# Two-layer attention and experts: turned contexts, weights and key tables put into the dead rows of Y during the expert slots, and a reordered rotary fill

**Trace summary.** How to read it: one execution, slowest core, us unless ns; L and a number is a source line. 1 busy time by engine, 2 the same in 40 slices (tenths; PEclk the granted TensorE clock), 3 DMA queues, 4 the chain that set the end, 5 groups by cost and what they waited for, 6 DMA issues and landing times. The chain is left out here.

```text
span 1401.5 us, 27155 instructions
## 1 busy us (share of the span) xinstructions
PE 1219.7 (87%) x8465; PEld 973.2 (69%) x8520; DVE 769.8 (55%) x2825; ACT 560.6 (40%) x1350; POOL 500.7 (36%) x895
## 2 busy tenths in 40 slices
PE   4699999999998999898999999656687878689996
PEld 3466667777755888788888898533455655589995
DVE  4687777777783487842412121147788876533331
ACT  2265565666665332233333333111354546133331
POOL 3334354454524244420000000256765543433331
PEclk9799999999999999999999999865799999799999
DMA  4776785756520950111111111356364597511110
GB/s 118 163 169 189 198 205 156 162 155 152 145 63 11 356 195 31 42 58 35 36 34 36 34 38 32 85 131 149 99 146 105 85 279 230 180 33 43 41 34 6
DMA packets 126580, 156.16 MB, mean 111 GB/s; under 512 B 19531, under 2 KB 112089, under 8 KB 121564
## 3 DMA queue, kind: packets, MB, share of 16 engines
q1 hardware_dynamic: 116648, 127.14, 35.2%
q0 software_dynamic: 9792, 27.30, 6.3%
HBM read 104.43 MB, written 52.32 MB: 112 GB/s over the span
## 5 line engine op out<-in xcount | busy, mean ns | idle before, releaser
L764 DVE CUSTOM_DVE_ANT_0 att_masked_scores<-att_S,Bm 128x256 bf16<-128x256 f32 x512 | 192.5, 419 | 69.4 <-PE att_S L508 55.4
L645 ACT ACTIVATE att_PT<-att_T 128x512 f32<-128x512 f32 x256 | 151.4, 595 | 93.6 <-PE att_T L527 84.8
L2437 ACT ACTIVATE moe_hT<-moe_H,moe_b 128x128 f32<-128x128 f32 x312 | 89.0, 369 | 194.9 <-PE moe_H L2350 193.6
L2350 PE MATMUL moe_H<-moe_aT,ff_w 128*128 128x128 f32 x1248 | 146.2, 275 | 8.4 <-DVE ff_w L2644 8.4
L2350 PEld LDWEIGHTS moe_H<-moe_aT,ff_w 128*128 128x128 f32 x1248 | 145.1, 192 | 11.7 <-DVE ff_w L2644 9.9
L2362 PE MATMUL moe_Z<-moe_W,moe_hT 128*128 x624 | 142.5, 381 | 0.8 <-DVE moe_z L2651 0.8
L1624 POOL DMA_INDIRECT L_W<-yd,dest x32 | 31.3, 977 | 278.4 <-POOLq L52 269.9
L2362 PEld LDWEIGHTS moe_Z<-moe_W,moe_hT 128*128 128x128 f32 x624 | 115.4, 190 | 15.5 <-issue 1.2
L2651 DVE TENSOR_TENSOR moe_z<-moe_Z,moe_b 128x256 f32<-128x256 f32 x39 | 16.5, 424 | 199.5 <-PE moe_Z L2362 199.5
L508 PE MATMUL att_S<-L_KS,L_QS 96*128 96x256 bf16 x512 | 99.3, 276 | 19.6 <-DMA L_KS<-att_k_dram 14.5
L527 PE MATMUL att_T<-L_QS,L_KS 99*128 99x256 bf16 x512 | 98.7, 273 | 4.8 <-issue 2.3
(11 more groups left out here) (465 smaller groups left out, 2385.5 us busy)
## 6 DMA issues: line engine op xcount, KB each, us to landing
moe_W<-in_L_ffn_W SPq DMA_DIRECT2D x16, 1024.0 KB, 13.7
xd<-zero SPq DMA_DIRECT2D x12, 1280.0 KB
L_W<-in_L_ffn_W POOLq DMA_DIRECT2D x12, 1024.0 KB, 15.3
att_q_dram<-att_pq SPq DMA_DIRECT2D x16, 384.0 KB
att_k_dram<-att_pk SPq DMA_DIRECT2D x16, 384.0 KB
L_QS<-att_q_dram SPq DMA_DIRECT2D x16, 384.0 KB
L_KS<-att_k_dram SPq DMA_DIRECT2D x16, 384.0 KB
moe_xs<-xd SPq DMA_DIRECT2D x39, 128.0 KB
```

The costliest lines, as they stand in the source:

```text
L645: nc.scalar.activation(PT[:, h % 8, :], bankT[h % 2][:, :], ACT.Exp).then_inc(exp_done, 1)
L764: ins = nc.vector.tensor_tensor_reduce(masked_scores[:, h % 2, u, :], bankS[h % 2][:, u * SEQ:(u + 1) * SEQ], masks[m // B][0][:, u * SEQ: ...
L2350: ins = nc.tensor.matmul(bankH[half][:, f * P:(f + 1) * P], w1s[:, cc, g * P:(g + 1) * P], xT[:, s % 2, cc * P:(cc + 1) * P], start=(cc == ...
L2437: ins = nc.scalar.activation(eT[:, s % 2, g * P:(g + 1) * P], bankH[half][:, f * P:(f + 1) * P], ACT.Relu, bias=b1[:, bass.ds(e * NF + g, 1)])
```

**Old kernel.**

| what | before |
|---|---|
| median of three runs | 1403.33 us |
| profiled execution, its own time | 1403.39 us |
| span of the profile | 1401.5 us |
| granted clock of PE, mean | 0.945 |
| PE busy | 1219.7 us (87%) |
| DVE busy | 769.8 us (55%) |
| ACT busy | 560.6 us (40%) |
| POOL busy | 500.7 us (36%) |
| DMA, mean over the span | 111 GB/s |

**Reference program.**

```python
x = x + tanh(g_xattn[0]) * L0_xattn(layernorm(x), ctx_1024, ...)   # self-attention, cross attention to ctx, feed-forward
x = x + tanh(g_ffn[0])   * L0_ffn(layernorm(x), ...)               # top 2 of 8 experts
x = x + tanh(g_xattn[1]) * L1_xattn(layernorm(x), ctx_1024, ...)   # the rotary stage
x = x + tanh(g_ffn[1])   * L1_ffn(layernorm(x), ...)               # top 1 of 8 experts

def L1_xattn(x, context, context_mask, Wq, bq, Wkv, bkv, Wo, bo):
    q = x @ Wq + bq
    k, v = split(context @ Wkv + bkv)
    q, k = rotary(heads(q)), rotary(heads(k))                      # 16 heads of 16
    scores = where(context_mask, q @ k.T * SCALE, -inf)
    return merge(softmax(scores) @ heads(v)) @ Wo + bo
```

**Modification.** During the cross attention, SyncE also writes each turned context to DRAM. In the expert block, one of eight tiles of 256 KB (three weight matrices, two key tables, three turned contexts) is loaded into the rows of Y after each late slot's row load. The rotary block reads them from there; it has no turning of contexts on PE and no copy of them on ACT. Its query tables are loaded once the first gather has landed. The first two sequences' inverse roots come closer together in POOL's list, and DVE takes keys and values 0 ahead of the sums. The load of the key mask `mcu`, and DVE's cast of it, move to after `stack(2, 1)` and ahead of `maxima(0, 0)`. Contexts 3 to 7 are loaded turned. Lines that begin with # name the place.

```diff
# attention_pipeline
+            def keep_context(m):
+                sp.wait_ge(*taken("c", m))
+                sp.dma_start(turned_ctx[m - B], flat(cT[:, :, :])).then_inc(ctx_kept, 16)
...
+                if has(b + 3) and cross(b + 3):
+                    keep_context(b + 3)
...
# banks of the rotary stage
-FILL = ("c", 0), ("k", 0), ("v", 0), ("x", 0), ("q", 0), ("c", 1), ("k", 1), ("v", 1), ("x", 1), ("q", 1), ("c", 2), ("k", 2), ("v", 2)
-LAST_FILL = {2: (("x", 2),), 5: (("q", 2),), 9: (("m", 0),), 12: (("x", 3),), 14: (("c", 3),)}
+FILL = ("k", 0), ("v", 0), ("x", 0), ("q", 0), ("k", 1), ("v", 1), ("x", 1), ("q", 1), ("k", 2), ("v", 2)
+LAST_FILL = {2: (("x", 2),), 5: (("q", 2),), 9: (("m", 0),), 12: (("x", 3),)}
...
# rotary_memory
+            "C": contexts + [by_chunk(part(("W1", "W2")[m // 4], 0, m % 4)) for m in range(ENTRY_CONTEXTS, B)],
+            "tables": {"cosk": entered["cosk"], "sink": entered["sink"], **{k: by_chunk(part("W1", 1, i)) for i, k in enumerate(tables)}},
+            "xn": [by_chunk(part("W2", 1, i)) for i in range(2)],
...
# load_rotary and load_rotary_tables
-    load_context_of(sp, mem, 0)
-    matrix("wk", mem["k_in"])
     columns("bk", mem["k_in"])
-    table("cosk", mem["k_in"])
-    table("sink", mem["k_in"])
-    matrix("wv", mem["v_in"])
     row("bv", mem["v_in"])
-    sp.dma_start(mem["mcu"][:, :], mem["keys"].rearrange("b (u p) -> p (b u)", p=P), allow_slow_non_contiguous=True).then_inc(mem["v_in"], 16)
-    matrix("wq", mem["q_in"])
-    columns("bq", mem["q_in"])
-    table("cosq", mem["q_in"])
-    table("sinq", mem["q_in"])
-    load_context_of(sp, mem, 1)
-    load_context_of(sp, mem, 2)
+
+
+def load_rotary_tables(sp, mem):
+
+    w, w_in = mem["w"], mem["w_in"]
+    for k in ("cosq", "sinq"):
+        sp.dma_start(mem["tables"][k][:, :, :], mem["tables_in"][k].rearrange("(c p) t -> p c t", p=P)).then_inc(mem["q_in"], 16)
+    sp.dma_start(w["bq"][:, :], w_in["bq"].rearrange("(c p) -> p c", p=P), allow_slow_non_contiguous=True).then_inc(mem["q_in"], 16)
     for k, rows in (("KS", mem["stack_rows"][0:3, :]), ("QS", mem["stack_rows"][1:4, :])):
...
# rotary_and_experts: sync queue
             load_rotary(sp, mem)
+            sp.wait_ge(gathered[0], 16 * NU * TOP)
+            load_rotary_tables(sp, mem)
...
             spread_parts(2, 1)
             stack(2, 1)
+            sp.dma_start(mem["mcu"][:, :], mem["keys"].rearrange("b (u p) -> p (b u)", p=P), allow_slow_non_contiguous=True).then_inc(kept_raw, 16)
             load_rest(sp, mem)
...
# tensor engine
+                product("k", m, w["wk"], C[m])
...
-            turn_context(0)
-            keys(0)
-            project_values(0)
-            turn_rows(0)
-            queries(0)
-            turn_context(1)
-            keys(1)
-            project_values(1)
-            turn_rows(1)
-            queries(1)
-            turn_context(2)
+            for m in range(2):
+                keys(m)
+                project_values(m)
+                turn_rows(m)
+                queries(m)
...
# scalar engine
-            bring_context(0)
             bring_rows(0)
             split(0, 1)
-            bring_context(1)
             split(0, 0)
             bring_rows(1)
             split(1, 1)
-            bring_context(2)
             split(1, 0)
             split(2, 1)
             bring_rows(2)
             split(2, 0)
             bring_rows(3)
-            bring_context(3)
...
# gpsimd
             gather(1)
             input_roots(0)
             parts(0, 1)
+            input_roots(1)
             parts(0, 0)
-            input_roots(1)
             gather(2)
...
# vector engine
+            dve.wait_ge(mem["k_in"], 16)
+            turned_keys(0)
+            dve.wait_ge(mem["v_in"], 16)
+            value_rows(0)
             sum_rows(0)
             input_moments(0)
-            dve.wait_ge(mem["k_in"], 16 * 4)
-            turned_keys(0)
+            sum_rows(1)
             input_norm(0)
-            dve.wait_ge(mem["v_in"], 16 * 3)
-            nc.vector.tensor_copy(mcf[:, :], mem["mcu"][:, :]).then_inc(kept_in, 1)
-            value_rows(0)
-            sum_rows(1)
             input_moments(1)
-            dve.wait_ge(mem["q_in"], 16 * 4)
+            dve.wait_ge(mem["q_in"], 16 * 3)
...
             input_moments(2)
+            dve.wait_ge(kept_raw, 16)
+            nc.vector.tensor_copy(mcf[:, :], mem["mcu"][:, :]).then_inc(kept_in, 1)
             for h in range(H // 2):
                 maxima(0, h)
...
# feed_forward_and_experts: sync queue, and new functions
+def entry_places(Y):
+
+    at = lambda i: Y[:, i * NU:(i + 1) * NU, :]
+    return [at(n) for n in range(ENTRY_CONTEXTS)], {k: at(ENTRY_CONTEXTS + i) for i, k in enumerate(ENTRY)}
+
+
+def load_entry(sp, Y, entry, entered, i):
+
+    contexts, places = entry_places(Y)
+    if i < len(ENTRY):
+        sp.dma_start(places[ENTRY[i]], entry[ENTRY[i]].rearrange("(c p) n -> p c n", p=P)).then_inc(entered, 16)
+    else:
+        n = i - len(ENTRY)
+        sp.dma_start(contexts[n], entry["contexts"][n].rearrange("p (c t) -> p c t", c=NC)).then_inc(entered, 16)
...
+                if s == EARLY_SLOTS:
+                    sp.wait_ge(r_turned, B)
+                if 0 <= s - EARLY_SLOTS < ENTRY_CONTEXTS + len(ENTRY):
+                    load_entry(sp, Y, entry, entered, s - EARLY_SLOTS)
```

More of the change, by code:

```diff
@@ L335, in load_context, with attention_pipeline @@
     sp.dma_start(mem["C"][:, :, :], mem["ctx_in"].rearrange("b (u p) d -> p (b u) d", p=P)).then_inc(mem["c_in"], 16)
-def attention_pipeline(nc, tag, c, mem, X, Y, cross, masks, fills, keys_out, loads, ff):
+def attention_pipeline(nc, tag, c, mem, X, Y, cross, masks, fills, keys_out, loads, ff, turned_ctx):
     layers = len(mem["layers"])
@@ L393, in attention_pipeline @@
         normed, gained, y_done, x_normed = sem("normed"), sem("gained"), sem("y_done"), sem("x_normed")
-        filled0 = sem("filled0")
+        filled0, ctx_kept = sem("filled0"), sem("ctx_kept")
         N_W, N_O = 6, 4
@@ L445, in _ @@
             sp.wait_ge(filled0, 16 * (len(fills) + 1))
+            sp.wait_ge(ctx_kept, 16 * B)
         @block.tensor
@@ L612, in bring_context @@
                 act.wait_ge(*full("c", m))
+                if m > B:
+                    act.wait_ge(ctx_kept, 16 * (m - B))
                 nc.scalar.activation(flat(cT[:, :, :]), bank_of("c", m)[:, :], ACT.Copy).then_inc(emptied("c", m), 1)
@@ L875, in rotary_tasks @@
     more = LAST_BEAT.get(h, ()) if b == B - 1 else ()
-    units = [(k, QUADS * b + d if k == "o" else b + d) for k, d in TASKS.get(h, ()) + ROUTE_TASKS.get(h, ())]
+    units = [(k, QUADS * b + d if k == "o" else b + d) for k, d in TASKS.get(h, ()) + ROUTE_TASKS.get(h, ()) if k != "c"]
     last = {"o": QUADS * B, "t": EARLY_SEQUENCES1 - 1, "l": EARLY_SEQUENCES1 - 1, "n": EARLY_SEQUENCES1 - 1}
@@ L889, in rotary_banks, with rotary_memory @@
     return {task: (i % 2, i // 2) for i, task in enumerate(order)}
-def rotary_memory(nc, ctx, tag, w_in, keys, key_off, tables, ctx_in, stack_rows):
+def rotary_memory(nc, ctx, tag, w_in, keys, key_off, tables, turned_ctx, stack_rows, Y):
     sb = lambda n, s, d=F32: ctx.enter_context(nc.sbuf_tensor(f"{tag}_{n}", s, d))
@@ L903, in rotary_memory @@
     PARTS = 3 * NC * SEQ // 2
-    w = {"wq": by_chunk(part("W2", 1, 0)), "wk": by_chunk(part("W2", 1, 1)), "wv": by_chunk(part("W2", 1, 2)), "wo": sb("wo", [P, NC, D])}
+    contexts, entered = entry_places(Y)
+    w = {"wo": sb("wo", [P, NC, D]), **{k: entered[k] for k in ("wq", "wk", "wv")}}
     w.update({k: sb(k, [P, NC]) for k in ("bq", "bk")})
@@ L907, in rotary_memory @@
     stacks = lambda a: a.rearrange("p (e h t) -> p e h t", e=3, h=H)
-    return {"w": w, "w_in": w_in, "keys": keys, "key_off": key_off, "tables_in": tables, "ctx_in": ctx_in, "stack_rows": stack_rows,
+    return {"w": w, "w_in": w_in, "keys": keys, "key_off": key_off, "tables_in": tables, "ctx_in": turned_ctx, "stack_rows": stack_rows,
             "W1": W1, "W2": W2, "w1s": w1s,
-            "C": [by_chunk(part(("W1", "W2")[m // 4], 0, m % 4)) for m in range(B)],
-            "tables": {k: by_chunk(part("W1", 1, i)) for i, k in enumerate(tables)},
+            "C": contexts + [by_chunk(part(("W1", "W2")[m // 4], 0, m % 4)) for m in range(ENTRY_CONTEXTS, B)],
+            "tables": {"cosk": entered["cosk"], "sink": entered["sink"], **{k: by_chunk(part("W1", 1, i)) for i, k in enumerate(tables)}},
+            "xn": [by_chunk(part("W2", 1, i)) for i in range(2)],
             "fq": part("W2", 1, 3), "fk": part("W1", 2, 0), "rq": part("W1", 2, 1), "rk": part("W1", 2, 2), "tq": part("W1", 2, 3),
-            "tk": part("W2", 2, 0), "cT": by_chunk(part("W2", 2, 1)),
+            "tk": part("W2", 2, 0),
             "pq": three(half["W2", 2][:, 2 * NC * SEQ:2 * NC * SEQ + PARTS]), "pk": three(half["W2", 3][:, 0:PARTS]),
@@ L927, in load_context_of @@
 def load_context_of(sp, mem, n):
```

(76 more changed lines are left out.)

**Forecast.** The prediction took the rotary fill to bound the kernel: no engine full, the beats waiting for the parts of queries 2 on POOL. Delay +11, turns -4, stores and loads +1 gave +8, so 1411 us, range 1400 to 1419.

**After the run.** Run time went up by 1.1%.

The kernel after takes 1420.77 us (median of four, 1419.46 to 1424.55) beside 1404.22 for the kernel before (median of four, 1402.29 to 1405.52). The ratio is 1.0109, with a 95% interval of 1.0084 to 1.0135: slower by 16.5 us by the medians.

What follows compares the result with a forecast made beforehand.

Steps and rivals of the forecast that it cites:

- The fill runs 10 us ahead, so the mask is issued near 964.5.: Rotary fill, SyncE's queue: everything up to the stacking of keys 2 about 10 us earlier, mask issued near 964.5 behind it.
- The two idle times of POOL that were to vanish: Rotary fill, POOL: idle 3.86 us before the first roots and 4.46 us before the third, most of it expected to go.
- The mask takes 5 us to land.: Rotary fill, mask's load: 5 us from issue to user instead of 7.5, so the first maximum starts near 969.5, 14 us later.
- From the first maximum to the parts of queries 2 it is 16 us.: Rotary fill: 16 us instead of 19.1, about 3 us of copy waits gone; parts start near 985.5, about 11 us late.
- The rest of POOL's list is serial, so the delay stays.: POOL's list from the parts of queries 2 up to the beats: serial, so the delay of about 11 us stays.
- The missing turns give back 4 us.: Maxima and beats: five context turns gone from PE, 1.06 us each, some off the path; about 4 us back with copies.
- Stores and loads elsewhere, +1 us.: Outside the rotary fill: eight stores and eight loads beside engines busy with other work, allowed 1 us.

**Why the prediction was right in direction and too small.**

The cause of the loss, stated outright: the change puts the load of the key mask behind the stacking of keys 2 in SyncE's queue, and DVE's wait for it ahead of the first maxima. DVE then idles 26.14 us. With the cast alone moved to a later place in DVE's list the kernel took 1399.93 us instead of 1420.77, and the kernel before, given that late load and early cast and nothing else, took 1423.74 us instead of 1404.45. The wait was forecast, and with it the direction: 1411 us, slower with a chance of 0.70. The time lies 1.8 us above the range, which ended at 1419, because three terms of the sum were mis-sized, all the same way: when the mask is issued, how long it takes to land, and what the missing turns give back. (The sizes below are read from one trace of each kernel. The two spans differ by 18.3 us and the medians by 16.5, so they add up to about 2 us more than the medians show.)

- **The fill runs 10 us ahead, so the mask is issued near 964.5.** This is the step that failed. The issue came at 970.14, and the stacking ahead of it ended only 4.35 us earlier than before (969.62 beside 973.97), or 6.5 us when both are counted from DVE's first memset in the rotary block. The two idle times of POOL that were to vanish, 3.86 and 4.46 us, did vanish, but new ones came: the change sums the rows of sequence 1 before sequence 0 is normalised, and these sums wait 7.18 us for the second gather. ACT turns to its first split only after the rows of sequence 0, so POOL stood still for 6.86 us. With the late cast, normalising sequence 0 first cut that wait from 7.16 to 2.87 us and brought the first maximum 4.1 us forward and the mask's issue 4.0 us, both counted from that memset. The other 2.2 us of the shortfall are the late start of the block in this trace (902.97 beside 900.82), for which no cause was found. The forecast took idle times out without following the new order of DVE's list.
- **The mask takes 5 us to land.** It took 7.40 us, where the kernel before shows 7.5. The forecast discounted a measured latency because it expected a quieter queue, and the queue wasn't quieter: from issue to landing (970.1 to 977.5 us) the mean busy share of the DMA engines was 0.98, and 0.90 in the same 7.4 us of the kernel before (903.6 to 911.0). In the profile's DMA rows the mask's bytes don't move before 975.1 us, 5.0 us after its issue; until then the engines move the stacked keys, which were issued ahead of it, and POOL's gathers. The Trainium skill, page DMA: Bandwidth & Descriptors, section Queues, rings and completion order, says that each DMA engine takes the descriptors of a ring in their order. This trace agrees as far as it goes: the small load of key rows issued right ahead landed 6.4 us after its issue, at about 976.0, and the mask at 977.5, both behind the stacked keys.
- **From the first maximum to the parts of queries 2 it is 16 us.** It was 15.7 us (977.65 to 993.35), where it had been 19.1: the copies it no longer had to wait for were done, as forecast.
- **The rest of POOL's list is serial, so the delay stays.** Right in kind: the parts of queries 2 were 18.6 us late, those of queries 3 were 18.5 us late, and the span ended 18.3 us late. The forecast had put the parts of queries 2 at 985.5, 11 us late, and they came at 993.35. The missing 8 us of that term are 5.6 from the later issue and 2.4 from the landing.
- **The missing turns give back 4 us.** They gave nothing that can be seen. One of the five turns lay between the parts of queries 2 and those of queries 3, and that stretch took 25.44 us before and 25.35 after; from there to the end it is 401.30 us before and 401.10 after. Over the seven traces this last stretch took 400.0 to 401.3 us in the three kernels that turn contexts there and 399.2 to 404.0 in the four that don't. So PE's saved time of about 1.06 us a turn did not show in the time; why it did not, no run tells.
- **Stores and loads elsewhere, +1 us.** Not resolved. With the eight stores of turned contexts alone added to the kernel before, the ratio was 0.9996 (0.9975 to 1.0016); the loads were not run by themselves.

What remains of the change once the wait is out is a gain: 1399.93 us, a ratio of 0.9970 (0.9952 to 0.9989). Issuing the mask's load early instead, with the cast left where the change has it, gave the same, 1400.06 us. With sequence 0 normalised first as well it is 0.9959 (0.9927 to 0.9990).

**What to carry to other kernels.**

A load that is moved late in a queue to make room for others has to be followed to the first instruction that waits for it, and that wait to everything behind it in the same engine's list. Here 2 KB of mask, first used by POOL at 979 us when the cast came later, were waited for by DVE from 951 us on, because the cast stood ahead of 24 maxima that don't use it: put the wait just ahead of its user, or the load ahead of the queue's long waits. When a fill is reordered, walk each engine's new list once before idle time is counted as gain, and keep a measured latency as it was measured.

**What the runs showed of the hardware.**

The mask's load is 2 KB in single bytes, and from its issue to the end of the wait for it it took 7.4 to 7.9 us in all six traces that have such a wait: 7.5 us behind the first loads of the kernel before (903.59 to 911.09, a wait of PE, whose values were held by a count that the mask's load shared with their weights), 7.43 in the kernel after (970.14 to 977.57), 7.56 with the late cast (969.86 to 977.42), 7.52 with sequence 0 normalised first as well (967.23 to 974.75) 7.85 in the kernel before with the mask late (974.67 to 982.52), and 7.56 in the kernel before with the stores alone (907.15 to 914.71). The Trainium skill, page DMA: Bandwidth & Descriptors, section Latency and other measured facts, names a fixed cost of about 2 us for a DMA; the mask's loads here lie far above it, while the 1 KB of biases that is the first load of the rotary block in the kernel after (issued at 902.21) landed 2.1 us after its issue.

The DMA rows of the kernel after split the 7.4 us. This is 974 to 978 us in 40 slices of 0.1 us, with the busy share of the DMA engines in tenths and the bytes that they moved:

```profile
DMA  9894996527999999997400699908968899989898
GB/s 323 92 128 41 128 246 82 41 0 41 42 2 3 3 3 3 3 2 2 0 0 0 184 225 184 164 20 123 225 184 246 246 328 348 328 328 369 307 348 287
DMA packets 2374, 0.56 MB, mean 141 GB/s; under 512 B 2119, under 2 KB 2130, under 8 KB 2374
```

From 975.1 to 975.9 us the engines are nearly full at 2 to 3 GB/s. By those slices that is about 2.1 KB in small packets, the size of the mask, so these are its single bytes. The load thus spent 5.0 us before its bytes moved, 0.8 us on its own bytes and 1.7 us until DVE went on (977.57). The three other traces with the late load show the same: 4.8 to 5.2 us, 0.8 to 0.9 us and 1.7 to 1.9 us. These parts are read from the rows; no run loaded the mask in an empty queue with something waiting for it, or with its bytes in longer pieces.
